# GCN layer of a four-layer graph network: edge sums turned to feature-major and accumulated on the transposed own rows

### Which function is being tuned?

```python
deg  = segment_sum(ones, dst) + 1                # edges and the loop
dinv = rsqrt(deg)
norm = (dinv[src] * dinv[dst])[:, None]
def agg(h):                                      # edges and loops
    return segment_sum(h[src] * norm, dst)
h = relu(layernorm(x))
h = relu(agg(h) @ W1 + b1)                       # 128 -> 512
x = x + relu(agg(h @ W2) + b2)                   # 512 -> 128
```

### What was edited?

- `wide_sums`, both additions of `own_and_sums`, the transposes after them and the copy to `nT` on ScalarE go.
- `own_and_edge_sums` transposes the own rows `na` straight into a PSUM bank, and six matmuls (three edge tiles, low and high halves as stationary) accumulate the edge sums on them feature-major, each over the reach of its tile only, 4x88, 4x96 and 4x48 columns.
- `own_and_sums` is one VectorE multiplication from that bank to `nT`, by `dinv` laid out along the free axis.
- That layout comes from a table `dinv_rows` in device memory: after `w_x2`, seven transposes, two ScalarE copies and one store make it, and each turn of `w_gcn` loads 512 of its values as a row spread to all 128 partitions into `nb`.
- `hidden` and `second_product` run four turns back instead of five.

```diff
-        w_gcn = Windowed(gc1, n_gcn, 1, 1, w_x2)
+        w_gcn = Windowed(gc1, n_gcn, 2, 1, w_x2)
...
+            def rows_of_dinv(n):
+                return dinv_rows[bass.ds(n * 512, 512)].rearrange("(a n) -> a n", a=1).to_broadcast([128, 512])
+
+            def store_dinv_rows():
+                stored(w_x2)()
+                sp.wait_ge(dinv_copied, 2)
+                sp.dma_start(dinv_rows.rearrange("(j a p) -> a j p", a=dinv_cols, p=128), xn[0:dinv_cols, 0:7, :]).then_inc(dinv_out, 16)
+                sp.wait_ge(dinv_out, 16)
...
+                        if also:
+                            of, buf = also
+                            sp.dma_start(buf[:, new.slot(4), 0:512], of(new.n)).then_inc(node_loaded[new.slot(4)], 16)
...
-                (stored(w_x2), node_io(w_gcn, n_gcn.inputs_read, [(h2, na)], [(z2, no, n_gcn.result, 6)])),
+                (store_dinv_rows, node_io(w_gcn, n_gcn.inputs_read, [(h2, na)], [(z2, no, n_gcn.result, 5)], also=(rows_of_dinv, nb))),
...
             def own_and_sums(t):
                 s4 = t.slot(4)
-                sums = pair[:, :].rearrange("p (q a f) -> p q a f", a=2, f=128)
-                so_far = by4(ntmp[:, t.slot(), :])
-                gsteps.begin(t)
                 dve.wait_ge(node_loaded[s4], w_gcn.loaded(t))
                 dve.wait_ge(gc1.summed, t.n + 1)
-                gsteps.inc(V.tensor_tensor(so_far, by4(na[:, s4, :]), sums[:, :, 0, :], ALU.add))
-                gsteps.wait()
-                gsteps.inc(V.tensor_tensor(so_far, so_far, sums[:, :, 1, :], ALU.add))
-                gsteps.wait()
-                V.tensor_tensor(by4(nt[:, s4, :]), so_far, each4(dinv, t.n), ALU.mult).then_inc(n_gcn.inputs_read, 1)
-                gsteps.end()
+                wait_past(dve, ghid_psum, 4 * (t.n - 1))
+                V.tensor_tensor(nT[:, t.slot(), :], bank[6 + t.slot()], nb[:, s4, 0:512], ALU.mult).then_inc(n_gcn.inputs_read, 1)
...
+            def copy_dinv_rows():
+                act.wait_ge(dinv_turned, 1)
+                act.wait_ge(xw_ready, NODE_TURNS)
+                for b, count in ((0, 4), (1, 3)):
+                    S.activation(xn[0:dinv_cols, 4 * b:4 * b + count, :], by4(bank[b][0:dinv_cols, :])[:, 0:count, :], ACT.Copy).then_inc(dinv_copied, 1)
+
             def w_gcn_step(at):
-                if at(5):
-                    hidden_half(at(5))
                 if at(4):
-                    act.wait_ge(n_gcn.turned, at(4).n + 1)
-                    S.activation(nT[:, at(4).slot(), :], bank[0][:, :], ACT.Copy).then_inc(n_gcn.turned_out, 1)
+                    hidden_half(at(4))
...
-            def wide_sums(t):
+            def turn_dinv():
+                pe.wait_ge(x2_norm, NODE_TURNS)
+                pe.wait_ge(w_x2.sums_out, NODE_TURNS)
+                for j in range(7):
+                    ins = T.transpose(bank[j // 4][0:dinv_cols, 128 * (j % 4):128 * (j % 4) + 128], dinv[:, dinv_cols * j:dinv_cols * (j + 1)], ident[:, :])
+                ins.then_inc(dinv_turned, 1)
+
+            def own_and_edge_sums(t):
+                to = bank[6 + t.slot()]
                 for q in range(4):
-                    for s in range(TILES):
-                        ins = T.matmul(pair[:, 256 * q:256 * q + 256], eq[:, t.slot(), s, 128 * q:128 * q + 128].bitcast(F32R),
-                                       halves[:, t.slot(), s, :, :].rearrange("p a f -> p (a f)").bitcast(F32R),
-                                       start=(s == 0), stop=(s == TILES - 1))
+                    f = slice(128 * q, 128 * q + 128)
+                    T.matmul(to[:, f], na[:, t.slot(4), f], ident[:, :], start=(q == 0), stop=False, is_transpose=True)
+                for s in range(TILES):
+                    for part in (low, high):
+                        ins = T.matmul(reached(to, s), part[:, t.slot(), s, :].bitcast(F32R), reached(eq[:, t.slot(), s, :], s).bitcast(F32R),
+                                       start=False, stop=(s == TILES - 1 and part is high))
                 return ins
 
             def w_gcn_step(at):
-                if at(5):
-                    t = at(5)
-                    pe.wait_ge(n_gcn.turned_out, t.n + 1)
+                if at(4):
+                    t = at(4)
+                    pe.wait_ge(n_gcn.inputs_read, t.n + 1)
                     hidden(t, nT[:, t.slot(), :])
                 if at(2):
                     t = at(2)
                     pe.wait_ge(gc1.eq_ready, t.n + 1)
                     pe.wait_ge(split_ready, t.n + 1)
-                    wait_past(pe, gc1.dve, 2 * t.n)
-                    wide_sums(t).then_inc(gc1.summed, 1)
+                    pe.wait_ge(node_loaded[t.slot(4)], w_gcn.loaded(t))
+                    wait_past(pe, n_gcn.inputs_read, t.n - 1)
+                    own_and_edge_sums(t).then_inc(gc1.summed, 1)
                 if at(4):
-                    t = at(4)
-                    pe.wait_ge(n_gcn.inputs_read, t.n + 1)
-                    wait_past(pe, n_gcn.turned_out, t.n)
-                    turn_rows(bank[0], lambda s: nt[:, t.slot(4), 128 * s:128 * s + 128]).then_inc(n_gcn.turned, 1)
-                if at(5):
-                    second_product(at(5))
+                    second_product(at(4))
```

More of the change, by code:

```diff
@@ L134, in build @@
         s3 = dram("s3", [NR, D])
+        dinv_rows = dram("dinv_rows", [NP])
         ident = sb("ident", [128, 128])
@@ L258, in build @@
         dummies_set = sem("dummy_rows_set")
-        targets_set = sem("d1_and_s3_set")
+        targets_set = dinv_out = sem("batched_targets_or_dinv_rows_set")
         gates = sem("pool_gates")
@@ L370, in build @@
         xw_ready = sem("wag_weighted_rows")
-        aggT_psum = sem("wag_sums_transposed")
-        aggT_out = sem("wag_sums_copied")
+        aggT_psum = dinv_turned = sem("batched_sums_or_dinv_transposed")
+        aggT_out = dinv_copied = sem("batched_sums_or_dinv_rows_copied")
         x2_ready = sem("x2_ready")
@@ L443, in win @@
             return tab[:, bass.ds(t.n, 1), :].rearrange("p a s -> p (a s)")
+        dinv_cols = 4 * NODE_TURNS // 7
+        assert dinv_cols * 7 == 4 * NODE_TURNS and dinv_cols <= 128
         block = ctx.enter_context(nc.Block())
@@ L538, in row_slots_free, with node_io @@
                 return lambda: sp.wait_ge(e.row_read, EDGE_TURNS)
-            def node_io(flow, inputs_read, ins, outs, sums=None):
+            def rows_of_dinv(n):
[5 more added lines that the diff above has]
+                sp.wait_ge(dinv_out, 16)
+            def node_io(flow, inputs_read, ins, outs, sums=None, also=None):
                 def step(at):
@@ L1130, in w_gcn_first @@
                     own_and_sums(at(3))
-                if at(6):
-                    z2_out(w_gcn, at(6))
                 if at(5):
-                    hidden_half(at(5))
+                    z2_out(w_gcn, at(5))
+                if at(4):
+                    hidden_half(at(4))
                 if at(1):
@@ L1147, in _ @@
             split = Steps(dve, split_steps, 1)
-            gsteps = Steps(dve, gc1.dve, 2)
             def own_and_sums(t):
                 s4 = t.slot(4)
-                sums = pair[:, :].rearrange("p (q a f) -> p q a f", a=2, f=128)
-                so_far = by4(ntmp[:, t.slot(), :])
-                gsteps.begin(t)
                 dve.wait_ge(node_loaded[s4], w_gcn.loaded(t))
                 dve.wait_ge(gc1.summed, t.n + 1)
-                gsteps.inc(V.tensor_tensor(so_far, by4(na[:, s4, :]), sums[:, :, 0, :], ALU.add))
-                gsteps.wait()
-                gsteps.inc(V.tensor_tensor(so_far, so_far, sums[:, :, 1, :], ALU.add))
-                gsteps.wait()
-                V.tensor_tensor(by4(nt[:, s4, :]), so_far, each4(dinv, t.n), ALU.mult).then_inc(n_gcn.inputs_read, 1)
-                gsteps.end()
+                wait_past(dve, ghid_psum, 4 * (t.n - 1))
+                V.tensor_tensor(nT[:, t.slot(), :], bank[6 + t.slot()], nb[:, s4, 0:512], ALU.mult).then_inc(n_gcn.inputs_read, 1)
             w3steps = Steps(dve, n_x3.dve, 1)
@@ L1224, in _ @@
                 (start_windows(w_x2, x1_whole), Part(NODE_TURNS, 5, w_x2_step)),
-                (start_windows(w_gcn), plain_windows(w_gcn, w_gcn_first, lambda at: None, 6, 1)),
+                (start_windows(w_gcn), plain_windows(w_gcn, w_gcn_first, lambda at: None, 5, 1)),
                 (start_windows(w_x3), plain_windows(w_x3, lambda at: None, w_x3_last, 4)),
@@ L1413, in _ @@
                 (nothing, all_nodes(w_x2_step, 6)),
-                (nothing, all_nodes(w_gcn_step, 5)),
+                (copy_dinv_rows, all_nodes(w_gcn_step, 4)),
                 (nothing, all_nodes(w_x3_step, 3)),
@@ L1630, in sums @@
                 return ins
-            def wide_sums(t):
-                for q in range(4):
-                    for s in range(TILES):
-                        ins = T.matmul(pair[:, 256 * q:256 * q + 256], eq[:, t.slot(), s, 128 * q:128 * q + 128].bitcast(F32R),
```

(15 more changed lines are left out.)

### Where does the old version spend its time?

How to read it: one execution, slowest core, us unless ns; L and a number is a source line. 1 busy time by engine, 2 the same in 40 slices (tenths; PEclk the granted TensorE clock), 3 DMA queues, 4 the chain that set the end, 5 groups by cost and what they waited for, 6 DMA issues and landing times.

```text
span 6393.7 us, 119488 instructions
## 1 busy us (share of the span) xinstructions
PE 5183.7 (81%) x31388; PEld 4099.8 (64%) x31388; DVE 4337.1 (68%) x15861; ACT 2873.2 (45%) x7253; POOL 3753.0 (59%) x3601
## 2 busy tenths in 40 slices
PE   0388888888887888888899999999997777756666
PEld 0165556555655777777677777777776677755555
DVE  8244444444444999999666666666666888778887
ACT  0133333333333999999222222222222333368887
POOL 1577777777776555555333333333326777767776
PEclk9998888888887999999999999999999999989999
DMA  9533333333333655556322222222226777756665
GB/s 209 182 66 66 65 64 66 66 66 66 66 66 61 195 192 191 192 193 193 102 81 82 81 81 81 81 81 81 81 71 194 251 249 250 246 171 186 186 188 175
DMA packets 571151, 841.65 MB, mean 132 GB/s; under 512 B 177675, under 2 KB 255929, under 8 KB 570297
## 3 DMA queue, kind: packets, MB, share of 16 engines
q1 hardware_dynamic: 411846, 557.30, 28.0%
q0 software_dynamic: 158336, 232.35, 16.3%
q10 hardware_dynamic: 915, 51.38, 2.4%
HBM read 555.73 MB, written 336.12 MB: 139 GB/s over the span
## 4 chain that ended last, share of the span: by engine, by line
PE 31%; POOL 23%; issue 18%; DVE 17%; DMA 8%; ACT 1%; DVEq 1%; POOLq 0%; SPq 0%; ACTq 0%
PE bank L1558 11%; PE bank L1563 11%; POOL x L640 8%; POOL rows L672 8%; POOL rows L628 7%; PE bank_pair L1636 4%; DMA rows<-z,wgidx 3%; DMA x<-mout,sidx 2%; DVE nstats L823 2%; DMA rows<-x,wgidx 2%; DVE stats L823 2%; DVE nt L1112 2%; DVE eq L1081 2%; PE bank_pair L1629 2%; DVE junk L849 2%
## 5 line engine op out<-in xcount | busy, mean ns | idle before, releaser
L672 POOL DMA_INDIRECT rows<-x,wgidx x1176 | 1136.5, 966 | 630.0 <-ACT xn L1253 301.1
L672 POOL DMA_INDIRECT rows<-h,wgidx x588 | 556.6, 947 | 1167.3 <-DVE wgidx L1068 1005.8
L628 POOL DMA_INDIRECT rows<-in_x_dram,gidx x784 | 770.0, 982 | 284.9 <-issue 225.0
L823 DVE BATCH_NORM_STATS2 stats<-rows 128x6 f32<-128x128 f32 x1960 | 425.6, 279 | 620.7 <-DMA rows<-in_x_dram,gidx 528.5
L1081 DVE TENSOR_SCALAR eq<-node_no,win_key 128x352 fp32r<-128x352 f32 (+2 forms) x2352 | 769.6, 383 | 16.0 <-PE bank_pair L1629 12.3
L1247 ACT ACTIVATE sd<-mv,eps_c 128x3 f32<-128x3 f32 (+1 forms) x490 | 145.6, 297 | 1407.2 <-DVE mv L827 1402.5
L1629 PE MATMUL bank_pair<-rows,eq 128*128 128x128 f32 x4704 | 582.3, 282 | 204.5 <-DMA rows<-z,wgidx 118.0
L672 POOL DMA_INDIRECT rows<-z,wgidx x588 | 594.5, 1011 | 250.7 <-issue 168.6
L1558 PE MATMUL bank<-gw,nhid 128*128 128x128 f32 x6272 | 732.7, 275 | 1.8 <-issue 1.8
L1558 PEld LDWEIGHTS bank<-gw,nhid 128*128 128x128 f32 x6272 | 715.9, 192 | 3.0 <-issue 3.0
L640 POOL DMA_INDIRECT x<-mout,sidx x392 | 636.1, 1623 | 136.3 <-issue 117.9
(11 more groups left out here) (161 smaller groups left out, 10481.7 us busy)
## 6 DMA issues: line engine op xcount, KB each, us to landing
na<-x SPq DMA_DIRECT2D x392, 256.0 KB
x<-nt SPq DMA_DIRECT2D x196, 256.0 KB
h<-no SPq DMA_DIRECT2D x196, 256.0 KB
na<-h SPq DMA_DIRECT2D x196, 256.0 KB
z<-no SPq DMA_DIRECT2D x196, 256.0 KB
na<-z SPq DMA_DIRECT2D x196, 256.0 KB
nb<-x SPq DMA_DIRECT2D x196, 256.0 KB
x<-no SPq DMA_DIRECT2D x196, 256.0 KB
```

The costliest lines, as they stand in the source:

```text
L628: pool.indirect_dma_start(rows[:, new.slot(), s, :], None, of, bass.IndirectOffsetOnAxis(ap=gidx[:, new.slot(), s:s + 1], axis=0))\
L672: pool.indirect_dma_start(rows4(t)[:, s, :], None, of, bass.IndirectOffsetOnAxis(ap=wgidx[:, t.slot(4), s:s + 1], axis=0))\
L823: steps.inc(V.bn_stats(st[:, s, :], rows_of(s)))
```

### How fast was the old version?

| what | value |
|---|---|
| time, median of 3 runs | 6406.0 us (6398.56 to 6408.93) |
| the profiled execution | 6395.65 us, span 6393.7 us |
| busy over the span | PE 81%, DVE 68%, POOL 59%, ACT 45% |
| 3200 to 4500 us (inside `w_gcn`) | PE 1300.00 us, DVE 898.46, ACT 289.25, POOL 415.81; granted clock 1.00; DMA share 0.25, 82 GB/s |
| 3050 to 3110 us (`w_x2` ends, `w_gcn` begins) | PE 36.46 us of 60.00; granted clock 0.80 |
| 5500 to 6300 us (`w_out`, mostly): L1675 | 128x512 x348, mean 464 ns; 128x352 x348, 330 ns; 128x192 x346, 271 ns |

### What did the forecast say?

TensorE was taken to bound the GCN pass; edge sums saving 0.87 us a turn, limited by an 8.14 us floor, left about 0.69 us in some 193 turns, 133 us, giving 6273 us, range 6250 to 6300 us.

### Did it help?

The edit saved 1.5% of the run time.

The changed kernel takes 6309.18 us (median of 4 runs, 6305.86 to 6310.66) where the kernel before took 6406.85 us beside it; the ratio is 0.9847, 95% interval 0.9835 to 0.9858. A second set of runs gave 6304.75 us and 0.9842 (0.9826 to 0.9858).

The account below looks back on a forecast made before the run.

Parts of the forecast that it names:

- 133 us: Whole kernel: forecast gain, about 0.69 us a turn in some 193 turns of the GCN pass.
- The step that failed: GCN turn: twelve wide edge-sum matmuls at 1.98 us replaced by six at 1.1 us, TensorE alone 8.86 to 7.99 us.
- the removed term: GCN turn: the twelve wide edge-sum matmuls that go were taken to stand in it with 1.98 us.
- The new term: GCN turn: six matmuls over 1856 columns, scaled from the output pass (2112 columns, 1.26 us) to 1.1 us.
- the floor: GCN turn: `second_product` waits for VectorE's two hidden chunks, so no turn falls below 8.14 us; 8.15 to 8.25 expected.
- TensorE as the bound: GCN pass: TensorE is the bound, busy 1300.00 of 1300 us from 3200 to 4500 us at granted clock 1.00.
- the VectorE additions and the ScalarE copy: GCN pass: these were hidden behind TensorE, so removing them brings nothing by itself.
- the 256 KB more of loads a turn: GCN pass: the added row load, with DMA at 0.25, should be hidden.
- the rival: GCN edge sums: short strided matmuls at 464 ns, 2.8 us instead of 1.98 us, 154 us more, 6560 us; slower 0.04.
- the store of the table: Start of the GCN pass: storing the table before the first node load costs perhaps 3 us.
- the shorter pipeline: GCN pass: the pipeline, one turn shorter, gives back about as much as the store's perhaps 3 us.

### Why was the prediction right in direction and too large in size?

**The main cause.** In the GCN pass TensorE works without a gap, and the change shortens its edge sums from 1.42 to 0.88 us a turn (by the profile's chain of waits, which gives every moment to one group only). With the other groups as they were, a turn falls from 8.86 to 8.34 us; over 193 turns with edge sums in the old steady state that is 100 us, and 97.7 us were measured (6406.85 to 6309.18 us, ratio 0.9847), where 133 us had been forecast.

**What brought it.** The old form held the one-hot matrix in the array and streamed 12 x 256 feature columns whatever nodes an edge tile could meet. The new one streams nodes, 1856 columns in place of 3072. With all 512 columns streamed in each of the six matmuls, the changed kernel took 6398.94 us beside 6399.95 us of the kernel before, and its sums took 1.40 us: the gain is the columns left out, nothing else.

**The step that failed.** The prediction took the twelve wide matmuls at the 1.98 us that the timeline gives their group, and the six new ones at 1.1 us, a saving of 0.87 us. The chain gives the twelve 1.42 us, and issuing them twice in the kernel before cost 273 us, 1.39 us a turn, so the removed term was too large by 0.56 us or a little more. The new term was too large as well, by 0.2 us: the chain gives the six 0.88 us, and issuing them twice cost about 169 us, 0.86 us a turn. The saving is 0.54 us, not 0.87. A group's duration begins where its first record does, and that one overlapped the end of the hidden matmuls. In the chain of the kernel before, those run until 3808.35 us, while the group of the sums begins at 3807.79 us; its first weight load stands at 3807.76 us, and its second only at 3808.19 us. The Trainium skill, "TensorE: Matmul & The Clock Gate", section "Step-by-step: what each phase is for", says that the queue draws weight loads ahead of running matmuls while the matmuls themselves stay in program order; the trace agrees as far as that early weight load goes.

**The second step: the floor.** The prediction said that a turn can't fall below 8.14 us, since the second product waits for VectorE's last hidden chunk, and that the turn would land just above it. The floor is real: with the edge sums of two of the three edge tiles left out the turn stopped at 8.13 us, and with the second product taken chunk by chunk as well, so that each group of its matmuls waits for its own hidden chunk only, it went on to 7.77 us, 72 us faster. But the changed kernel doesn't reach it: with 0.54 us saved TensorE's own work is 8.86 - 0.54 = 8.32 us, and taking the wait away, with the second product chunk by chunk, left the turn at 8.35 us. So the prediction judged an oversized gain to be capped by the floor, and took the cap for the time; had it left the floor out, it would have been further off. Its range didn't follow its own floor either: 6250 us asks for 0.81 us a turn, where 8.86 - 8.14 allows 0.72. The last turns of the kernel before, without edge sums, held both facts: their chain has 3.44 us of hidden matmuls, 0.44 us of transposes, a gap of 0.46 us, and 3.81 us of the second product, which takes 3.57 us where nothing waits before it. So TensorE's own work in them is 3.44 + 0.44 + 3.57 = 7.45 us of the 8.14, and the edge sums were worth 8.86 - 7.45 = 1.41 us.

**What was right.** TensorE as the bound; that the VectorE additions and the ScalarE copy brought nothing by themselves (VectorE's busy time between 3200 and 4500 us fell from 898 to 741 us, TensorE stayed at 1300 of 1300, and when the changed kernel, which lacks them, streamed all 512 columns, it was no faster than the kernel before); that the 256 KB more of loads a turn are hidden (without them 6303.34 us beside 6304.75 us of the changed kernel); and that the rival, short strided matmuls at 464 ns each, didn't come about: they took 0.88 / 6 = 0.147 us each. That price was a duration, too, and no more a cost than the 1.98 us: in the changed kernel the six show mean durations of 264 to 362 ns. At the start of the pass, the store of the table was forecast to cost 3 us and the shorter pipeline to give as much back: the first node load came 7.9 us after the last statistics of the pass before in place of 4.6 us, and the first hidden matmul still came after 23.1 us in place of 25.6 us.

**A page's figure beside it.** The Trainium skill, "TensorE: Matmul & The Clock Gate", section "Back-to-back issue gap", gives columns over 2.4 GHz plus 2.5 ns as the gap of one isolated matmul at full clock; an estimate by that page for the six is 0.79 us. The chain has 0.88 us at a granted clock of 1.00, 0.09 us more.

### What carries over to other kernels?

Where one engine is busy without a gap, price a group on it by the chain of waits or by start to start over a whole turn. Its own duration overlaps its neighbours, and the time from its start to the start of the next group can be off as well (0.96 us here for six matmuls that cost 0.88); then check that the groups of a turn add up to the turn (1.98 us didn't: 3.44 + 1.98 + 0.44 + 3.57 is 9.43, not 8.86). A floor that another engine sets binds only if the bound engine's own work really gets below it. With a one-hot matrix, put the axis that has the known zeros on the streamed side: columns left out there are time, while the zeros of a one-hot matrix that was held stationary saved nothing here: 1.42 / 12 = 0.118 us for 256 streamed columns, where matmuls with dense weights took 0.233 us for 512.

### What did the runs show of the hardware that was not expected?

At the granted clock of 1.00 a float32 matmul of 512 columns cost 3.44 / 4 = 0.86 us, its two records together, and a single-pass one (float32r, one record) over high or low halves 0.233 us; three of these replace the float32 one at 0.70 us. With the first product done so, and the second chunk by chunk, the turn fell from 8.34 to 7.70 us and the kernel took 6182.78 us where the kernel before took 6421.71, although ScalarE and VectorE had to make the halves; the second product chunk by chunk alone had left the turn as it was. Twelve matmuls of 256 streamed columns and six of 512 cost the same, 1.42 and 1.40 us: the number of columns set the price, and six weight loads more added at most 0.02 us.
